# Half of chunk 0's channels prepared ahead of the scans, the other half inside them

**Profile.** The page is one execution under the profiler, slowest core; times in us unless marked ns, Lnnn a source line. Parts: engine busy times, 40 slices in busy tenths (PEclk is TensorE's granted clock), DMA queues, the critical chain, the costliest instruction groups (busy, mean ns, idle before and its releaser), DMA issues. The chain is left out here.

```text
span 1809.3 us, 25479 instructions
## 1 busy us (share of the span) xinstructions
PE 1269.2 (70%) x5905; PEld 896.7 (50%) x5906; DVE 1452.7 (80%) x2756; ACT 891.4 (49%) x1740; POOL 1163.3 (64%) x790
## 2 busy tenths in 40 slices
PE   4566667658558567666766765755799999999792
PEld 2334434435435444443444453543577777777551
DVE  2699999999999999999999998964355555555597
ACT  3766566656655656755746655411233333333232
POOL 0546645759848848956966976846455555555698
PEclk8878679779688678788867958766899999999896
DMA  7202102103202302302310310229755555555676
GB/s 233 74 20 69 30 18 70 41 27 112 79 18 96 104 1 85 120 12 60 119 39 24 118 63 19 71 89 380 217 169 163 163 166 167 163 166 166 250 242 212
DMA packets 114393, 200.56 MB, mean 111 GB/s; under 512 B 16898, under 2 KB 76548, under 8 KB 114308
## 3 DMA queue, kind: packets, MB, share of 16 engines
q1 hardware_dynamic: 93284, 133.48, 23.9%
q0 software_dynamic: 21024, 66.09, 10.2%
HBM read 124.80 MB, written 74.71 MB: 110 GB/s over the span
## 5 line engine op out<-in xcount | busy, mean ns | idle before, releaser
L854 POOL TENSOR_TENSOR dbu<-dtu,bb 128x1024 f32<-128x1024 f32 x256 | 603.7, 2359 | 313.8 <-DVE hc L942 302.9
L933 DVE TENSOR_TENSOR_SCAN h<-da_ps,carry,dbu 128x512 f32<-128x512 f32 x512 | 627.6, 1267 | 32.2 <-ACT da_ps L792 27.1
L792 ACT ACTIVATE da_ps<-dt,a_neg 128x512 f32<-128x512 f32 x512 | 348.9, 682 | 315.0 <-DVE h L933 313.3
L687 PE MATMUL cb_ps<-bc,sel 128*128 128x512 bf16 x256 | 118.7, 464 | 410.5 <-DVE hc L942 410.4
L1365 POOL DMA_INDIRECT results<-g,place x224 | 214.3, 957 | 202.5 <-issue 123.3
L698 PE MATMUL y_ps<-identity,hc 128*128 128x128 f32 x2048 | 344.5, 325 | 0.0
L698 PEld LDWEIGHTS y_ps<-identity,hc 128*128 128x128 f32 x2048 | 309.3, 171 | 38.5 <-issue 23.9
L942 DVE TENSOR_TENSOR hc<-h,cb_ps 128x1024 f32<-128x1024 f32 x256 | 307.9, 1203 | 5.1 <-DVE masks L502 1.7
L687 PEld LDWEIGHTS cb_ps<-bc,sel 128*128 128x128 bf16 x256 | 26.3, 103 | 524.4 <-DVE hc L942 513.3
L1260 PE MATMUL ps<-wgu,gT 128*128 x896 | 233.6, 384 | 0.8 <-DVE gT L1480 0.8
L396 POOL DMA_INDIRECT expert_rows<-x,rows_at x192 | 193.5, 1008 | 60.2 <-issue 40.7
(11 more groups left out here) (170 smaller groups left out, 1818.5 us busy)
## 6 DMA issues: line engine op xcount, KB each, us to landing
xg<-expert_rows SPq DMA_DIRECT2D x224, 160.0 KB
bb<-b_rows SPq DMA_DIRECT2D x128, 256.0 KB, 3.3
wgu<-results SPq DMA_DIRECT2D x32, 768.0 KB, 4.7
wgu<-guT_d SPq DMA_DIRECT2D x8, 1024.0 KB
expert_rows<-pads POOLq DMA_DIRECT2D x2, 2560.0 KB, 13.5
xT<-xT_d SPq DMA_DIRECT2D x8, 512.0 KB, 3.9
xr<-x_d SPq DMA_DIRECT2D x8, 512.0 KB, 5.1
x_rows<-x SPq DMA_DIRECT2D x8, 512.0 KB, 4.2
```

The lines of the kernel that those rows point to most:

```text
L687: pe.matmul(cb_ps[:], sel[:, NST + n:NST + n + 1].to_broadcast([4 * BC, P]), bc3[:, par, :], start=True, stop=True).then_inc(cb_full, 1)
L792: act.activation(da_ps[:, m, :], dt[:, par, mt, :], ACT.Exp, scale=a_neg[:, mt, n:n + 1]).then_inc(da_full, 1)
L854: pool.tensor_tensor(dbu[:, s % 2], dtu[:, MH * half:MH * (half + 1), :], bb[:, n, :].unsqueeze(1).to_broadcast([P, MH, CH]), ALU.mult).th ...
L933: ve.tensor_tensor_scan(h[:, s % HR, m, :], da_ps[:, m, :], dbu[:, s % 2, m, :], carry[:, n, m0 + m:m0 + m + 1], ALU.mult, ALU.add).then_i ...
```

**Timings so far.**

| what | value |
|---|---|
| measured times | 1811.19 us median of 3 (1810.73 to 2065.99) |
| the profiled execution | 1811.11 us, span 1809.3 us |
| first scan starts | 64.71 us |
| last scan group starts | 1200.44 us |
| VectorE busy, 0 to 65 us | 14.97 us |
| VectorE busy, 65 to 190 us | 117.89 us of 125 |
| VectorE busy, 190 to 1200 us | 964.87 us of 1010 |
| all 512 scans: idle of VectorE before them, by what ended it | ScalarE's decay 27.1 us, GpSimd 2.5 us |
| ScalarE: a table load; an Ln, 128x512 | 1.28 us; 0.63 us |
| VectorE: one tap alone; one of nine in a row | 0.75 us; 0.67 us |
| VectorE: a SOFT; a multiplication by C | 0.69 us; 1.20 us |
| GpSimd: dt*u and dt*u*B, each | 2.34 us |

**Task.**

```python
# Mamba block, then layer norm, then a mixture of experts, then layer norm. x: (1, 4096, 256)
xz = x @ W_in.T; x_in, z = split(xz, 2)              # 512 channels each
xc = silu(causal depthwise conv of 4 taps(x_in) + b_conv)
dt = softplus(xc @ W_dt.T + b_dt)
Bm, Cm = xc @ W_B.T, xc @ W_C.T                      # 16 states
A = -exp(A_log)
h[t] = exp(dt[t] * A) * h[t-1] + dt[t] * Bm[t] * xc[t]   # per channel and state
y[t] = sum over states of h[t] * Cm[t]
x = layernorm(x + (y * silu(z)) @ W_out.T)
# experts: softmax router, 6 of 32 experts for each token, plus a shared expert
x = layernorm(x + moe(x))
```

**Change tried.** The load of the first chunk of xT is issued first, then the half of W_in that makes x_in, then the conv weights; these three constants have a semaphore of their own. The other half of W_in is a load of its own, further down. In the prologue VectorE does the three taps of one channel tile in a row and then the next tile's, instead of one tap for all four tiles; ScalarE waits for each tile's taps, exponentiates A_log behind BC, and does DT, ABS, EXP, LN kind by kind for tiles 0 and 1 only. Those of tiles 2 and 3 are done in steps 0 to 3 of chunk 0, and GpSimd's dt*u for them in step 4 instead of 2. Within chunk 0 all other prepared work but GATE comes two steps later (`FIRST`), at the latest in step 31. In all chunks the four LN stand in steps 27 and 29, two each, instead of 26, 27, 27, 28, and the four SOFT in steps 28, 29, 30, 31 instead of 28, 29, 29, 30.

```diff
--- before.py
+++ after.py
@@ -80,14 +80,14 @@
     15: [("BC", 0)], 16: [("GT", SIDE + 2)], 17: [("DT", 0)], 18: [("ABS", 0), ("GT", SIDE + 3)], 19: [("EXP", 0)],
     20: [("DT", 1)], 21: [("ABS", 1)],
     22: [("DT", 2), ("EXP", 1)], 23: [("ABS", 2)], 24: [("DT", 3), ("EXP", 2)], 25: [("ABS", 3)],
-    26: [("EXP", 3), ("LN", 0)], 27: [("LN", 1), ("LN", 2)], 28: [("LN", 3)], 30: [("NORM", 0)],
+    26: [("EXP", 3)], 27: [("LN", 0), ("LN", 1)], 29: [("LN", 2), ("LN", 3)], 30: [("NORM", 0)],
 }
 VE_STEPS = {
     1: [("GATE", 1)],
     4: [("LG", SIDE + 1)], 6: [("CHOOSE", 0)], 7: [("CONV", 1)], 8: [("CONV", 2), ("CONV", 3)],
     9: [("PLACE", SIDE)],
     16: [("BC", 0)], 17: [("GATE", 0)], 25: [("OUT", 1)], 27: [("OUT", 0), ("STATS", 0)],
-    28: [("SOFT", 0)], 29: [("SOFT", 1), ("SOFT", 2)], 30: [("SOFT", 3)],
+    28: [("SOFT", 0)], 29: [("SOFT", 1)], 30: [("SOFT", 2)], 31: [("SOFT", 3)],
 }
 AFTER = BEHIND | LATE | {"STATS", "NORM", "RSTD"}
 
@@ -117,6 +117,14 @@
                 28: [("CHOOSE", AGAIN)], 30: [("PLACE", SIDE + AGAIN)]}),
     (POOL_STEPS, {22: [("RSTD", 0)]}),
 )}
+
+
+SHIFT = 2
+FIRST = {id(steps): {s: [u for v, of in sorted(steps.items()) for u in of
+                         if s == (v if u[0] == "GATE" else min(v + SHIFT, SW - 1))] for s in range(SW)}
+         for steps in (PE_STEPS, ACT_STEPS, VE_STEPS, POOL_STEPS)}
+OWN_ACT = {0: [("DT", 2), ("DT", 3)], 1: [("ABS", 2), ("ABS", 3), ("EXP", 2), ("EXP", 3)], 2: [("LN", 2), ("LN", 3)]}
+OWN_VE = {3: [("SOFT", 2), ("SOFT", 3)]}
 AHEAD_TOO = AHEAD | {"ABS", "EXP", "LN", "CONV", "SILU", "SOFT"}
 BEHIND_TOO = BEHIND | {"STATS", "NORM", "RSTD"}
 PROLOGUE = [("IN", m) for m in range(KI)] + [("BC", 0)] + [("DT", m) for m in range(KI)]
@@ -132,6 +140,8 @@
 def tasks(steps, s, ahead, behind, late):
     if not ahead:
         steps = LAST[id(steps)]
+    elif not behind:
+        steps = FIRST[id(steps)]
     return [u for u in steps.get(s, []) if (ahead or u[0] not in AHEAD_TOO) and (behind or u[0] not in BEHIND_TOO)
             and (late or u[0] not in LATE)]
 
@@ -556,6 +566,7 @@
         after.banks.append(ctx.enter_context(nc.psum_tensor("px_side", [P, CH], F32))[:])
 
         s_w = sem("weights_landed")
+        s_in = sem("input_projection_landed")
         s_xT = [sem(f"xT_landed{i}") for i in range(2)]
         brow_done = sem("brow_done")
         brow_stored = sem("brow_stored")
@@ -583,27 +594,32 @@
         zg_done = sem("zg_done")
 
         block = ctx.enter_context(nc.Block())
-        NW = 10
+        NW, NIN = 8, 3
 
         @block.sync
         def _(sp):
+            xT_d = A["xT"].rearrange("(k p) t -> p k t", p=P)
+            w_in_d = A["W_inT"].rearrange("(k p) n -> p k n", p=P)
+            sp.dma_start(xT[:, 0], xT_d[:, :, 0:CH]).then_inc(s_xT[0], 16)
             for dst, src in (
-                (w_in[:], A["W_inT"].rearrange("(k p) n -> p k n", p=P)),
+                (w_in[:, :, 0:DI], w_in_d[:, :, 0:DI]),
                 (w_conv[:], A["W_conv"].rearrange("(m p) t -> p m t", p=P)),
                 (b_conv[:], A["b_conv"]),
+            ):
+                sp.dma_start(dst, src).then_inc(s_in, 16)
+            for dst, src in (
+                (a_neg[:], A["A_log"].rearrange("(m p) s -> p m s", p=P)),
+                (w_bc[:], A["W_BC3T"].rearrange("(k p) n -> p k n", p=P)),
                 (b_dt[:], A["b_dt"]),
-                (w_bc[:], A["W_BC3T"].rearrange("(k p) n -> p k n", p=P)),
-                (a_neg[:], A["A_log"].rearrange("(m p) s -> p m s", p=P)),
                 (w_dt[:], A["W_dtT"].rearrange("(k p) n -> p k n", p=P)),
                 (sel_f[:], A["sel3"]),
                 (ident[:], A["ident"]),
+                (w_in[:, :, DI:], w_in_d[:, :, DI:]),
                 (w_out[:], A["W_outT"].rearrange("(k p) n -> p k n", p=P)),
             ):
                 sp.dma_start(dst, src).then_inc(s_w, 16)
             after.load_constants(sp, A)
-            xT_d = A["xT"].rearrange("(k p) t -> p k t", p=P)
             x_d = A["x"].rearrange("(j p) d -> p j d", p=P)
-            sp.dma_start(xT[:, 0], xT_d[:, :, 0:CH]).then_inc(s_xT[0], 16)
 
             def load_rows(o):
 
@@ -700,10 +716,13 @@
                                        stop=(s % NST == NST - 1 and m == MH - 1 and t % 2 == 1), skip_group_check=True)
                 mm.then_inc(ytr_done, 1)
 
-            pe.wait_ge(s_w, 16 * NW)
+            pe.wait_ge(s_in, 16 * NIN)
+            for u in PROLOGUE:
+                if u[0] == "BC":
+                    pe.wait_ge(s_w, 16 * NW)
+                part(u, 0, KI if u[0] in LONG else KD, 0, 0, use_no(u, "prologue", None))
             pe.wait_ge(prepv, 1)
-            for u in PROLOGUE:
-                part(u, 0, KI if u[0] in LONG else KD, 0, 0, use_no(u, "prologue", None))
+
             def body(c, par, when):
                 ahead, behind, late = when
                 for s in range(SW):
@@ -798,14 +817,25 @@
                 act.wait_ge(scan_done, (SW * c + s + 1) * MH)
                 act.activation(carry[:, n, m0:m0 + MH], h[:, s % HR, :, CH - 1], ACT.Copy).then_inc(carry_done, 1)
 
-            act.wait_ge(s_w, 16 * NW)
-            act.activation(a_neg[:], a_neg[:], ACT.Exp).then_inc(prep, 1)
-            act.wait_ge(prepv, 2)
-            order = [("IN", m) for m in range(KI)] + [("SILU", m) for m in range(KI)] + [("BC", 0)]
-            order += [(kind, m) for m in range(KI) for kind in ("DT", "ABS", "EXP", "LN")]
-            for kind, m in order:
+            def own(kind, m):
+
                 of = ("DT", m) if kind == "ABS" else (kind, m)
                 task((kind, m), 0, 0, use_no(of, "prologue", None) if of in PROLOGUE else None)
+
+            act.wait_ge(s_in, 16 * NIN)
+            for m in range(KI):
+                own("IN", m)
+            for m in range(KI):
+
+                act.wait_ge(conv_step, (TAPS - 1) * (m + 1))
+                act.activation(u_sb[:, m, :], u_sb[:, m, :], ACT.Silu).then_inc(u_done, 1)
+            act.wait_ge(s_w, 16 * NW)
+            own("BC", 0)
+            act.activation(a_neg[:], a_neg[:], ACT.Exp).then_inc(prep, 1)
+            for kind in ("DT", "ABS", "EXP", "LN"):
+                for m in range(MH):
+                    own(kind, m)
+            act.wait_ge(prepv, 2)
 
             def body(c, par, when):
                 ahead, behind, late = when
@@ -816,6 +846,9 @@
                     elif behind:
                         keep_state(c - 1, SW - 1)
                     decay(c, par, s, 1)
+                    if not behind:
+                        for kind, m in OWN_ACT.get(s, ()):
+                            own(kind, m)
                     for u in tasks(ACT_STEPS, s, *when):
                         q, qpar = chunk_of(u, c, par)
                         of = ("DT", u[1]) if u[0] == "ABS" else u
@@ -861,7 +894,7 @@
                 ahead, behind, late = when
                 for s in range(SW):
                     times_b(c, s)
-                    if s == 2:
+                    if s == (2 if behind else 4):
                         times_u(c, par, 1)
                     if ahead and s == SW - 1:
                         times_u(c + 1, 1 - par, 0)
@@ -946,21 +979,33 @@
 
             ve.memset(xin[:, :, 0:TAPS - 1], 0.0).then_inc(head_done, 1)
             ve.memset(carry[:], 0.0)
+            ve.wait_ge(s_in, 16 * NIN)
+            for m in range(KI):
+                for k in range(1, TAPS):
+                    if k == 1:
+                        ve.wait_ge(tap0_done, m + 1)
+                    else:
+                        ve.wait_ge(conv_step, (TAPS - 1) * m + k - 1)
+                    ve.scalar_tensor_tensor(u_sb[:, m, :], xin[:, m, k:k + CH], w_conv[:, m, k:k + 1], u_sb[:, m, :],
+                                            ALU.mult, ALU.add).then_inc(conv_step, 1)
+            ve.wait_ge(conv_step, KI * (TAPS - 1))
+            ve.tensor_copy(xin[:, :, 0:TAPS - 1], xin[:, :, CH:CH + TAPS - 1]).then_inc(head_done, 1)
             ve.wait_ge(s_w, 16 * NW)
             ve.tensor_copy(sel[:], sel_f[:]).then_inc(prepv, 1)
+            task(("BC", 0), 0, 0, use_no(("BC", 0), "prologue", None))
             ve.wait_ge(prep, 1)
             ve.tensor_scalar(a_neg[:], a_neg[:], -1.0, None, ALU.mult).then_inc(prepv, 1)
-            ve.wait_ge(prepv, 2)
-
-            for kind, of in (("CONV", range(1, TAPS)), ("BC", range(1)), ("SOFT", range(KI))):
-                for m in of:
-                    task((kind, m), 0, 0, use_no(("BC", 0), "prologue", None) if kind == "BC" else None)
+            for m in range(MH):
+                task(("SOFT", m), 0, 0, None)
             after.vector_constants(ve)
 
             def body(c, par, when):
                 behind = when[1]
                 for s in range(SW):
                     scans(c, s)
+                    if not behind:
+                        for u in OWN_VE.get(s, ()):
+                            task(u, 0, 0, None)
```

**After the run.** Change in run time: -0.45%.

The changed kernel takes 1802.8 us (median of 6 runs, 1802.65 to 1804.16), the kernel before 1811.2 us (median of 6 runs: five of 1809.14 to 1811.74 and one of 2065.99): a ratio of 0.9955, 95% interval 0.9945 to 0.9965. That is 8.4 us less, 0.45%. The forecast was 1796 us, 15.2 us less. The profiled execution took 1804.16 us with a span of 1802.3 us.

What follows compares the result with a forecast made beforehand. One chain of loads, matmuls, softplus and products was taken to bound the kernel up to the first scan, VectorE after it. 17.8 - 1.3 - 1 + 2 - 2.2 = 15.3 us less gave 1796 us, within 1791 to 1803.

Steps and rivals of the forecast that it cites:

- 17.8 us earlier: Start to first scan: 8.1 us from earlier loads, 2.1 from taps by tile, the rest from two tiles' softplus; scan about 47.
- An earlier first scan moves the end one for one: After the first scan VectorE sets the pace, busy 118 of 125 us in chunk 0, and everything behind waits for it.
- The part of chunk 0 done between its scans: Early chunk 0: two SOFT between scans cost 1.3 us, the Ln pair's table loads in step 2 about 1 us.
- +2 us for fewer LN stalls: End of chunk 0: two steps with Ln, 27 and 29, instead of three save about 2 us.
- -2.2 for three SOFT in step 31: End of chunk 0: the shift crowds three SOFT together; GpSimd's dt*u of chunk 1 waits for the second, about 2.2 us.
- stay as they are: Later chunks: hardly a stall at the Ln steps before (0.16 us), so no change was expected there.
- 15.3: Whole kernel: the forecast's sum of gains and losses in us, 17.8 - 1.3 - 1 + 2 - 2.2.
- The slower way that the forecast named: Expert stage, 600 us, TensorE busy 82%: 9% less clock would cost some 34 us and end at 1830.

**Why the prediction was wrong: the start was right, the way to the end was not.**

The main cause of the gain is the earlier load. xT and half of W_in first let TensorE begin at 6.92 instead of 14.91 us, and in this kernel that reached the end: with the load of xT put back behind the others, the changed kernel took 1812.16 us, against 1811 us before the change (TensorE then began at 17.01 us, 2.1 later than before the change). What the change did besides, preparing only half of chunk 0 ahead, gained 8.9 us more at the first scan and gave nearly all of it back: with all of chunk 0 prepared ahead again the kernel took 1804.0 us, 1.2 above the changed kernel's 1802.8, a difference that the intervals do not separate.

Below, a lead is how much earlier a scan starts than the same scan of the kernel before, read from the profiled executions. Point by point:

- The first scan was forecast 17.8 us earlier and came 17.6 us earlier, at 47.09 us. The nearness is partly luck. A table load of 1.28 us, which had run while ScalarE waited for weights, moved behind the first projection; against it, chained taps took 0.75 us each instead of 0.79 (0.5 us in all), and from the BC matmuls to the first scan it was 23.65 us instead of the forecast's 24.2. And four kernels with the same code up to the first scan started it at 46.81 to 48.65 us.
- "An earlier first scan moves the end one for one" held for the loads: with xT put back, TensorE started 10.1 us later and the last scan came 10.0 us later. It is no answer to what the work moved in between costs.
- The part of chunk 0 done between its scans was sized at 2.3 us and took 3.9: beside the two SOFT (1.27 us) and the LN pair (a step of 5.17 instead of 3.78 us), steps 1, 4 and 5 grew by 0.2, 0.3 and 0.8 us. In step 5 ScalarE had the postponed IN copy and tap to do and waited for the matmuls ahead of them, which ran at a granted clock of 0.50 until 1.99 us into the step; in kernels where the clock had risen before that step, the same work left it at 3.49 us.
- The end of chunk 0 was sized at +2 us for fewer LN stalls and -2.2 for three SOFT in step 31. Measured: +4.1 and -5.3. The mechanism was as forecast, GpSimd waiting for dt and the next scan for GpSimd, at about twice the size; step 31 took 8.91 us. With chunk 0's LN and SOFT left in their own steps, step 31 took 5.19 us and the kernel 1799.7 us.
- The step that failed outright: that the later chunks, which showed hardly a stall, "stay as they are". Leads fell there by another 2.9 us. The LN pairs saved 0.25 us in step 26, and one SOFT less saved 0.6 in step 29, but the last SOFT in step 31 ran beside GpSimd's product, took up to 1.96 us instead of 0.69, and the step took 5.2 to 5.4 us instead of mostly 3.6 to 4.3. The forecast had weighed what ScalarE saves, and not beside what the moved VectorE instruction would run, though six SOFT of the trace before had shown it: five took about 1.66 us and one 0.97. Net these steps cost 1.2 us over chunks 1 to 6. The other 1.7 us lie in steps 0 to 25, mostly where TensorE's granted clock rose later in the step than before: step 14 of chunk 4 took 4.32 us for 3.48, step 8 of chunk 7 5.77 for 5.33. With the old grouping in the later chunks the kernel took 1798.9 us.
- In all, of the 6.9 us between 15.3 and 8.4, 0.2 are missing at the first scan, 1.6 in steps 0 to 6 of chunk 0, 0.3 in steps 7 to 25, 0.9 at its end, 2.9 in the later chunks and 1.0 behind the last scan. With chunk 0's LN and SOFT not late and the old grouping in the later chunks together, the kernel took 1795.29 us, 15.4 us less than before the change. That this is the 15.2 of the forecast is luck in part: the 1.6 us of steps 0 to 6 were lost there too, and chunks 1 to 7 gave 1.5 us that nobody had forecast.
- From the last scan (9.4 us earlier) to the end, by the medians, about 1 us more was lost. The forecast had nothing there. In the traces this stretch, with the same code, took from 607.3 us to 613.1 us, so this is within what it varies by itself. The slower way that the forecast named, a lower clock in the expert stage, did not come: the mean granted clock from the last scan to the end was 0.92 before and 0.93 after.

Why the SOFT is slow there: an instruction of VectorE that reads two operands from SBUF did not run at a slower pace beside GpSimd's product, it stood until that was over. Started 1.24 us into a product it took 1.66 us, started 0.96 us into one 1.94 us, started 0.5 us after a dt*u 2.82 us, and each time it ended 0.55 us after GpSimd did. The page "SBUF — State Buffer" of the Trainium skill, section "Who interferes with whom", says so as a rule: a VectorE instruction with two SBUF inputs and a GpSimd instruction that reads SBUF share a port pair, and whichever is issued later is blocked for the whole of the other. By that rule the scans, which take one operand from PSUM, would be left alone, and the trace agrees: a scan took 1.25 to 1.28 us throughout. Going by the starts in the trace, one place does not fit the order of the rule: in step 31 of chunk 0 the third SOFT of a row started 0.44 us after GpSimd's dt*u and still took 0.68 us, and it was the dt*u that took 3.34.

What the granted clock did to the leads: with the old grouping in the later chunks the lead at the last scan came out 4.2 us better in its course from chunk 1 on, and only 0.7 of that lie in the steps that it changes. Another 3.4 lie in steps where ScalarE waits for TensorE's matmuls, and there the traces show a step the longer, the later in it the granted clock rose from 0.50 to 1.00 (step 14 of chunk 4: 3.48 us when it rose 0.57 us before the step, 3.62 at 1.07 us into it, 4.32 at 2.46). The reason is the pace of the matmuls: four of them took 2.22 us in the first case and 3.62 in the last. So a kernel moved by some microseconds wins or loses up to 1.1 us in single steps without any change in them. What stays open: no run held the clock still, so how much of each time here comes from it is read from traces alone, and no run took apart the stretch behind the last scan. Nor is it shown why step 31 of chunk 3 took 5.86 us before the change, where the same step of the other later chunks took 3.6 to 4.3.

**What to carry to other kernels.**

The earlier start of the first chain was worth its full length here, where the scans on VectorE, and all that follows, wait for it in one chain, so look first at which load its first instruction waits for, and put that load and the small constants beside it ahead of all that is needed later. Work moved from ahead of a saturated engine's loop to inside it must be paid in that loop, so count it there, with the waits that it causes in the engines around, before counting the earlier start. When an instruction of VectorE with two SBUF operands is moved to another step, read off which GpSimd instruction will run at that moment: the price here went from 0.69 to 2.82 us with the place alone. And where an engine waits for matmuls, compare the granted clock of the same step in both traces before a difference of some tenths of a microsecond is put down to the change.

**What the runs showed of the hardware that was not expected.**

- The block works in both directions. A dt*u of GpSimd takes 2.34 us alone and took 2.78 and 3.34 us when it began while one SOFT, or a row of them, was running.
- A cast of 128x128 by VectorE, 0.21 us before the change, took 2.36 us after it, beside the same dt*u (it ran from 42.36 us, GpSimd from 42.30 to 44.64):

```profile
42.36 2.36 DVE L523 CAST tri<-tri_f 128x128 bf16<-128x128 f32 x1
```

It cost nothing there, since VectorE had to wait for GpSimd's next product anyway (2.38 us before the first scan).

- The moment at which the granted clock rises decides the length of a step: the same step 8 of chunk 7 took 4.66 us when the clock rose 0.27 us after its start, and 5.77 us when it rose 2.86 us after it. TensorE had worked at the lower clock up to then in both.
- A wait removed can uncover a table load: the 1.28 us of ScalarE's first one had been free under the wait for the weights.
